# Scatter windows per pair of batches, a float32r lookup table and one tile in eight looked up on the matmul engine, in a graph-convolution kernel

## The chip, the core and the metric

The kernel runs on one core of a Trainium2 chip. A core has five engines with queues of their own: TensorE (PE in the rows, its weight loads PEld), VectorE (DVE), ScalarE (ACT), GpSimd (POOL) and SyncE (SP). The metric is the device time of one execution in microseconds (us); of the kernel before the median of three runs counts. The trace comes from a further execution; its span runs from the first to the last instruction.

## The reference, cut to what matters

There are 12,500 nodes with 32 features (8 scalars `s`, 8 vectors `v` of three) and 400,000 edges, sorted by destination. Each edge takes the row of its source node, weighs it with a matrix that a small network makes of the edge's own 32 features, and adds the result to its destination node.

```python
h = jax.nn.relu(edge_feat @ W1 + b1)
w = (h @ W2 + b2).reshape(e, 4, MUL, MUL)
w_000, w_011, w_101, w_110 = (w[:, 0], w[:, 1], w[:, 2], w[:, 3])
s_e = s[src]
v_e = v[src]
m0 = ALPHA * (jnp.einsum('ei,eio->eo', s_e * sh0[:, None], w_000) + C110 * jnp.einsum('eim,em,eio->eo', v_e, sh1, w_110))
m1 = ALPHA * (jnp.einsum('ei,em,eio->eom', s_e, sh1, w_011) + jnp.einsum('eim,eio->eom', v_e * sh0[:, None, None], w_101))
out0 = jax.ops.segment_sum(m0, dst, num_segments=n)
out1 = jax.ops.segment_sum(m1.reshape(e, MUL * 3), dst, num_segments=n).reshape(n, MUL, 3)
...
x = _layernorm(x + ..., axis=-1)
```

## The kernel before, in words

Edges lie on the 128 partitions. 128 edges are a **tile** (3125 of them), four tiles a **batch** (782), eight batches an **iteration** (98; the last has six batches). Each engine runs through the batches in its own program order, written out by hand, and the engines are held together by counting semaphores; two buffers (`u % 2`) stand behind most tiles. For batch `u`:

- **Source rows.** GpSimd gathers the source rows of a tile from memory by one indirect DMA into `rows` (L390). `rows` has room for eight batches, so the gathers of a batch wait until the batch eight earlier has been read (`scaled`, `prods_done`). Not every tile is gathered: in three batches of an iteration the fourth tile is **picked** instead. The node table lies in SBUF, split in three bf16 pieces `x_high`, `x_mid`, `x_low`. VectorE compares the low bits of the wanted node (`key_row`) with a constant and makes one-hot `masks` (8 groups of 128, L779 and L786, in two halves); TensorE multiplies masks and table pieces into `pick_ps` (8 x 3 bf16 matmuls, L447); VectorE selects by the node's high bits (`multiply_pick` L797, `sum_pick` L806) and writes the row into `rows`.
- **Edge weights.** TensorE makes `hid_ps` of two batches at once (L408), ScalarE applies the bias and relu (L548), TensorE makes `w_ps` (L417, L423).
- **Messages.** VectorE makes `v_sh` and its sum for two batches at once (L727, L739), then for each batch `prod_s` (L732), two products (L744, L754), `sum_s` (L761) and a last product (L764); ScalarE scales the rows (`inputs`, L560).
- **Scatter.** ScalarE makes one-hot marks of each edge's destination within a window of nodes (L567 to L575). TensorE sums the four tiles' messages into four strips of `win_ps` (L434); VectorE sums those over input channels to `win_sum` (L858); TensorE turns the window so that nodes lie on the free axis (L464, `turn_window`); VectorE adds it to `acc` at the batch's first node (L872). In VectorE's order `win_sum` of a batch stands between the two products of the next one.

SyncE loads edge data, source indices and wanted nodes a half iteration ahead. After the last batch `acc` is folded, normalised and stored.

```python
PICK_AT = (6, 9, 11)
...
            for u in (3, 1, 0, 2):
                sp.wait_ge(gathered[u], landed(i, u, TILES))
            load_src(2 * i + 2, 0)
...
def by_dma(i, u, last):
    return tiles(u, last) - is_picked(i, u)
```

Of the kernel before, what the change touches and what calls it, by code (L numbers as in the profile page):

```python
# [6 lines left out]
P = 128  # L7
F32 = mybir.dt.float32
BF16 = mybir.dt.bfloat16
I32 = mybir.dt.int32  # L10
# [6 lines left out]
TILES = 4  # L17
# [3 lines left out]
WINDOW = 64  # L21
NEAR = P // TILES
MARKS = TILES * NEAR + WINDOW
# [35 lines left out]

PICK_T = TILES - 1  # L60
LOWS = 8
KEYS = LOWS * P
PICK_AT = (6, 9, 11)
PICKS = len(PICK_AT)
PICKED_BATCHES = tuple(sorted(b % UNROLL for b in PICK_AT))

PICK_STEPS = {1: (0, 0, 3), 2: (0, 3, 5), 3: (0, 5, 8), 4: (1, 0, 2), 5: (1, 2, 6), 6: (1, 6, 8),
              7: (2, 0, 5), 0: (2, 5, 8)}
# [3 lines left out]
C_EYE, C_NEAR, C_FAR, C_FOLD, C_PIECE, C_LANE, C_ALL = 0, 128, 160, 224, 256, 259, 260  # L72
# [12 lines left out]
def build(nc, x_rows, x_cols, x_table, src, pick_keys, pick_src, dst, dst_first, first_cols, dst_rows, feat,  # L85
          sh, w1, b1,
          w2, b2, self_in_w, consts, key_consts, high_consts, out, n_tiles):
    n_nodes = out.shape[0]
    n_batches = -(-n_tiles // TILES)
    padded = first_cols.shape[1]  # L90
    n_iters = -(-n_batches // UNROLL)
    tail = n_batches - UNROLL * (n_iters - 1)
    tail_tiles = n_tiles - TILES * (n_batches - 1)
# [3 lines left out]
    assert n_iters >= 4 and n_steps >= 4 and tail >= 2 and tail % 2 == 0 and 1 <= tail_tiles <= TILES  # L97
# [3 lines left out]
    picks = PICKS * (n_iters - 1)  # L101
    assert UNROLL == 8 and LOAD <= tail <= PICK_AT[0] and pick_src.shape[1] == picks
    assert pick_keys.shape[1] == (picks + 1) * P
# [3 lines left out]
    with ExitStack() as ctx:  # L107
# [27 lines left out]
        lane_first = sb("lane_first", [P, padded], I32)  # L135
# [9 lines left out]

        x_high = sb("x_high", [P, LOWS, highs, ROW], BF16)
        x_mid = sb("x_mid", [P, LOWS, highs, ROW], BF16)
        x_low = sb("x_low", [P, LOWS, highs, ROW], BF16)
        key_const = sb("key_const", [P, LOWS, P], I16)
# [4 lines left out]
        node_slot = [sb(f"node_slot{j}", [P, P], I16) for j in range(PICKS)]  # L154
        key_row = sb("key_row", [P, P], I16)
# [3 lines left out]
        hidden = [sb(f"hidden{s}", [P, 2, P]) for s in range(2)]  # L159
# [38 lines left out]
        nodes_in = [sem(f"nodes_in{j}") for j in range(PICKS)]  # L198
        keys_found = sem("keys_found")
        masks_built = sem("masks_built")  # L200
# [56 lines left out]

        def tiles(u, last):

            return tail_tiles if last and u == tail - 1 else TILES  # L260

        def is_picked(i, u):

            return u in PICKED_BATCHES and (u == PICK_AT[0] or not isinstance(i, int) or i > 0)

        def landed(i, u, n):

            if u not in PICKED_BATCHES:
                return 64 * i + 16 * n
            return 48 * i + (48 if u == PICK_AT[0] else 64)  # L270

        def pick_for(i, u):

            return PICKS * i + {6: 1, 1: -1, 3: 0}[u]

        def by_dma(i, u, last):

            return tiles(u, last) - is_picked(i, u)
# [11 lines left out]
        def _(sp):  # L290
# [22 lines left out]
            for to, what in ((key_const[:, :, :].rearrange("p a e -> p (a e)"), key_consts),  # L313
                             (high_const[:, :], high_consts), (pick_nodes[:, :], pick_src)):
                sp.dma_start(to, what).then_inc(picks_in, 16)

            def load_nodes_of(k, j):

                sp.dma_start(node_slot[j][:, :], pick_keys[:, bass.ds((k - 1) * P, P)].broadcast_to([P, P])
                             ).then_inc(nodes_in[j], 16)  # L320

            load_nodes_of(1, 0)


# [10 lines left out]
            def step(i, first, more):  # L335
# [4 lines left out]
                load_nodes_of(PICKS * i + 2, 1)  # L340
                load_nodes_of(PICKS * i + 3, 2)
# [5 lines left out]
                load_nodes_of(PICKS * i + 4, 0)  # L347
                if more or tail > LOAD:
                    for u in (6, 4, 5, 7):
# [718 lines left out]
```

## Time and profile before

| | |
|---|---|
| median of three runs | 3613.55 us (3611.54 to 3614.96) |
| the profiled execution: own time, span | 3610.75 us, 3608.9 us |
| granted TensorE clock, mean | 0.997 of full |
| busy share: TensorE, VectorE, ScalarE, GpSimd | 93%, 91%, 61%, 75% |
| gathers (indirect DMAs) | 2834, mean 0.955 us of GpSimd |
| DMA | 35 GB/s mean over the span |

A share of busy time does not say by itself which engine sets the pace: a busy time leaves out what an engine spends between two instructions, and matmuls overlap one another. What an engine waits for, and how far apart its instructions start, is read from the timeline and the waits.

### The profile page before, as it was taken

To read this page: it belongs to the slowest core of one execution; us is meant where nothing else is said; L and a number is where in the kernel's file an instruction comes from. 1 tells how busy PE (TensorE), PEld (TensorE's weight loads), DVE (VectorE), ACT (ScalarE), POOL (GpSimd) and SP (SyncE) were. 2 spreads that over 40 slices of the span, in tenths; PEclk is the share of its full clock that TensorE was granted. 3 is DMA by queue.
4 is the path that set the end of the run, shared out by engine and by line. 5 is a ranking of instruction groups with operands and counts; after the bars stand their busy time and mean duration, and the time that the engine had idled before them with its cause. 6 is when DMAs were issued, how large, how long until landed. Compare 5 with 4: busy or idle time off the path is not lost.

```text
span 3608.9 us, 99732 instructions
## 1 busy us (share of the span) xinstructions
PE 3355.1 (93%) x25837; PEld 1689.0 (47%) x25837; DVE 3281.4 (91%) x7777; ACT 2185.4 (61%) x8626; POOL 2706.5 (75%) x2838
## 2 busy tenths in 40 slices
PE   5999999999999999999999999999999999999997
PEld 2444444444444444444444444444444444444443
DVE  7999999999999999999999999999999999999997
ACT  4656666666666666666666666666666666666665
POOL 7777777777777777777777777777777777777774
PEclk9999999999999999999999999999999999999999
DMA  4111111111111111111111111111111111111111
GB/s 115 33 33 32 33 32 33 32 33 32 33 32 33 32 33 32 33 32 33 32 33 32 33 32 33 32 33 32 33 32 32 30 32 33 32 33 32 33 33 38
DMA packets 222633, 125.40 MB, mean 35 GB/s; under 512 B 147743, under 2 KB 196852, under 8 KB 222196
## 3 DMA queue, kind: packets, MB, share of 16 engines
q0 software_dynamic: 90688, 46.61, 9.9%
q1 hardware_dynamic: 131924, 78.55, 8.4%
q8 instruction: 8, 0.13, 0.0%
q14 instruction: 13, 0.11, 0.0%
HBM read 123.32 MB, written 1.60 MB: 35 GB/s over the span
## 4 chain that ended last, share of the span: by engine, by line
PE 26%; DVE 22%; POOL 21%; issue 19%; DMA 5%; DVEq 5%; ACT 1%; POOLq 1%; SPq 0%; ACTq 0%
POOL rows L390 21%; PE pick_ps L447 14%; DVE win_sum L858 6%; DMA rows<-x_rows_dram,src_slot 4%; DVE prod L754 4%; PE hid_ps L408 3%; PE w_ps L423 3%; DVEq L864 3%; DVE prod L744 3%; PE win_ps L434 3%; DVE sum_s L761 2%; DVE prod_s L732 2%; PE win_ps L464 2%; DVE inputs L739 1%; DVE rows L806 1%
## 5 line engine op out<-in xcount | busy, mean ns | idle before, releaser
L390 POOL DMA_INDIRECT rows<-x_rows_dram,src_slot x2834 | 2706.3, 955 | 867.5 <-issue 789.5
L560 ACT ACTIVATE inputs<-rows,sh_slot 128x32 f32<-128x32 f32 x3125 | 744.7, 310 | 678.4 <-DVE rows L806 432.8
L423 PE MATMUL w_ps<-w_sb,hidden 64*128 64x256 f32 x6250 | 805.1, 377 | 0.1
L548 ACT ACTIVATE hidden<-hid_ps,b_sb 128x256 f32<-128x256 f32 x782 | 363.3, 465 | 721.2 <-PE hid_ps L408 720.7
L447 PE MATMUL pick_ps<-x_high,masks 128*128 128x384 bf16 (+1 forms) x2328 | 775.1, 333 | 0.1
L447 PE MATMUL pick_ps<-x_low,masks 128*128 128x384 bf16 (+1 forms) x2328 | 767.1, 330 | 0.0
L447 PE MATMUL pick_ps<-x_mid,masks 128*128 128x384 bf16 (+1 forms) x2328 | 767.1, 330 | 0.0
L744 DVE TENSOR_TENSOR prod<-w_ps,inputs 128x768 f32<-128x768 f32 x782 | 740.1, 946 | 0.0
L567 ACT ACTIVATE dist<-cst,dst_sb 128x32 f32<-128x32 f32 x3125 | 738.6, 310 | 0.0
L434 PE MATMUL win_ps<-prod,onehot 128*32 128x360 f32 x6250 | 636.7, 478 | 10.9 <-DVE prod L764 6.8
L423 PEld LDWEIGHTS w_ps<-w_sb,hidden 64*128 64x128 f32 x6250 | 603.2, 189 | 61.7 <-ACT hidden L548 0.9
L754 DVE TENSOR_TENSOR prod<-w_ps,inputs 128x512 f32<-128x512 f32 x782 | 531.4, 680 | 0.0
L408 PE MATMUL hid_ps<-feat_slot,w_sb 128*64 128x256 f32 x3128 | 425.2, 393 | 29.1 <-DVE b_pieces L689 29.1
L464 PE MATMUL win_ps<-onehot,win_sum 128*40 128x64 f32 x1564 | 230.5, 229 | 201.6 <-DVE win_sum L858 192.1
L858 DVE TENSOR_REDUCE win_sum<-win_ps 128x40 f32<-128x360 f32 x782 | 408.3, 522 | 2.7 <-PE win_ps L434 2.5
L464 PEld LDWEIGHTS win_ps<-onehot,win_sum 128*40 128x40 f32 x1564 | 141.1, 115 | 458.0 <-DVE win_sum L858 409.5
L575 ACT ACTIVATE onehot<-dist,one_col 128x192 f32<-128x192 f32 x782 | 344.4, 440 | 1.1 <-PE win_ps L464 1.1
L732 DVE TENSOR_TENSOR prod_s<-w_ps,rows 128x256 f32<-128x256 f32 x782 | 326.8, 418 | 4.4
L761 DVE TENSOR_REDUCE sum_s<-prod_s 128x32 f32<-128x256 f32 x782 | 318.9, 408 | 0.0
L447 PEld LDWEIGHTS pick_ps<-x_high,masks 128*128 128x128 bf16 x2328 | 226.2, 97 | 178.8 <-issue 1.6
L417 PE MATMUL w_ps<-b_pieces,ones 64*128 64x512 bf16 x1563 | 305.5, 387 | 1.5 <-issue 1.5
L447 PEld LDWEIGHTS pick_ps<-x_low,masks 128*128 128x128 bf16 x2328 | 228.0, 98 | 159.0 <-issue 0.6
(68 smaller groups left out, 2283.0 us busy)
## 6 DMA issues: line engine op xcount, KB each, us to landing
feat_slot<-feat_dram SPq DMA_DIRECT2D x196, 256.0 KB
rows<-x_rows_dram,src_slot POOLq DMA_INDIRECT x2834
node_slot<-pick_keys_dram SPq DMA_DIRECT2D x292, 32.0 KB
sh_slot<-sh_dram SPq DMA_DIRECT2D x196, 32.0 KB
src_slot<-src_dram SPq DMA_DIRECT2D x196, 8.0 KB
y_sb<-x_table_dram SPq DMA_DIRECT2D x1, 1664.0 KB, 11.5
dst_sb<-dst_dram SPq DMA_DIRECT2D x1, 1568.0 KB, 6.4
first_sb<-dst_first_dram SPq DMA_DIRECT2D x1, 1568.0 KB, 10.8
```

The source lines that it names most:

```text
L390: pool.indirect_dma_start(out=rows[:, u, t, :], out_offset=None, in_=x_rows, in_offset=bass.IndirectOffsetOnAxis(ap=src_slot[u // LOAD][:, ...
L408: mm = pe.matmul(hid_ps[half:half + HALF, :, t % 2, :], w1_sb[:, t, :], feat_slot[slot][:, at:at + 2 * P], start=True, stop=True)
L423: mm = pe.matmul(w_ps[u % 2][:, t, :], hidden[u % 2][at:at + HALF, t % 2, :], w2_sb[at:at + HALF, :], start=False, stop=t % 2 == 1 or t == ...
L434: mm = pe.matmul(win_ps[at:at + NEAR, u % 2, 0:PRODS], hot[:, at:at + NEAR], terms[:, t, :, :, :].rearrange("e b i o -> e (b i o)"), start ...
L447: mm = pe.matmul(pick_ps[:, 0:some * ROW], masks[j][:, low, :], table[:, low, 0:some, :].rearrange("p h c -> p (h c)"), start=low == 0 and ...
L464: pe.matmul(win_ps[at:at + SUMS, u % 2, TURN_COL:TURN_COL + WINDOW], win_sum[u % 2][0:k, :], onehot[u % 2][0:k, TILES * NEAR:MARKS], start ...
L560: op = act.activation(inputs[:, u % 2, t, 0:ROW], rows[:, u, t, :], ACT.Copy, scale=sh_slot[u // LOAD][:, u % LOAD, t, 0:1])
L567: act.activation(dist[:, t * NEAR:(t + 1) * NEAR], cst[:, C_NEAR:C_NEAR + NEAR], ACT.Abs, bias=neg_local[:, bass.ds((UNROLL * i + u) * TIL ...
L732: dve.tensor_tensor(prod_s[:, 0:n, :, :], w[:, :, W011:W_ALL].rearrange("p t (o i) -> p t o i", o=MUL), r[:, :, S_COL:ROW].unsqueeze(2).br ...
L744: dve.tensor_tensor(p[:, :, 0:3, 0:MUL, :], w[:, :, W101:W000].rearrange("p t (i o) -> p t i o", o=MUL).unsqueeze(2) .broadcast_to([P, n, ...
L754: dve.tensor_tensor(p[:, :, 3:BLOCKS, 0:MUL, :], w[:, :, W000:W011].rearrange("p t (b i o) -> p t b i o", b=2, o=MUL), y[:, :, S_COL:ROW + ...
L858: dve.tensor_reduce(win_sum[u % 2][0:k, :].rearrange("n (b o) -> n b o", b=BLOCKS), win_ps[0:k, u % 2, 0:PRODS].rearrange("n (b i o) -> n ...
```

## The change

1. **Pairs.** Two consecutive batches now have the same tile boundaries: edges are reordered on the host so that each tile of the even batch and the same tile of the odd one lie in one run of 256 sorted edges. The odd batch's scatter adds to the even one's strips in `win_ps`; `win_sum`, turn and `acc` come once a pair, and the window is 96 nodes wide, where it was 64. ScalarE makes the window's marks once a pair, and the relu once a pair over 512 columns.
2. **Table.** Two float32r pieces, `x_high` and `x_low`, take the place of three bf16 ones; the masks are float32r too.
3. **Picks.** The fourth tile of every odd batch is picked (one tile in eight; not in the first two pairs, nor in the last): four an iteration, where it was three. A pick has 8 x 2 matmuls, half of them at the odd step and half at the next even one.
4. **Masks.** VectorE makes half of a pick's masks by comparison (4 of 8 groups); ScalarE makes the other half by |key - constant| (four instructions) and relu(1 - distance) (one).
5. SyncE now waits for `keys_found` before it loads wanted nodes, for two picks by one DMA.

```diff
+F32R = mybir.dt.float32r
-WINDOW = 64
 NEAR = P // TILES
+WINDOW = 3 * NEAR
+PAIRS = UNROLL // 2
-PICK_AT = (6, 9, 11)
-PICKS = len(PICK_AT)
+FREE = 2
+SOME_LOWS = LOWS // 2
...
+            return u % 2 == 1 and (not isinstance(i, int) or i > 0 or u // 2 >= FREE) and not is_last_pair(u, last)
...
-        masks = [sb(f"masks{j}", [P, LOWS, P], BF16) for j in range(PICKS)]
+        masks = [sb(f"masks{s}", [P, LOWS, P], F32R) for s in range(2)]
...
-                load_nodes_of(PICKS * i + 2, 1)
-                load_nodes_of(PICKS * i + 3, 2)
+                sp.wait_ge(keys_found, PAIRS * i + 1)
+                load_nodes_of(PAIRS * i + 4, 1)
                 for u in (3, 1, 0, 2):
                     sp.wait_ge(gathered[u], landed(i, u, TILES))
                 load_src(2 * i + 2, 0)
...
-                    mm = pe.matmul(win_ps[at:at + NEAR, u % 2, 0:PRODS], hot[:, at:at + NEAR],
-                                   terms[:, t, :, :, :].rearrange("e b i o -> e (b i o)"), start=True, stop=True)
+                    mm = pe.matmul(win_ps[at:at + NEAR, v, 0:PRODS], hot[:, mark + at:mark + at + NEAR],
+                                   terms[:, t, :, :, :].rearrange("e b i o -> e (b i o)"),
+                                   start=u % 2 == 0, stop=u % 2 == 1 or t >= n_even)
...
-                    for q, table in enumerate((x_high, x_mid, x_low)):
-                        mm = pe.matmul(pick_ps[:, 0:some * ROW], masks[j][:, low, :],
+                    for q, table in enumerate((x_high, x_low)):
+                        mm = pe.matmul(pick_ps[:, 0:some * ROW], masks[s][:, low, :],
                                        table[:, low, 0:some, :].rearrange("p h c -> p (h c)"),
...
-                        if not slow and (not first or u > 0):
-                            turn_window(i, u - 1)
+                        if not slow and u % 2 == 0 and (not first or u > 0):
+                            turn_window(i, u - 2)
...
+            def key_distances(k, s):
+
+                act.wait_ge(keys_found, k)
+                for low in range(SOME_LOWS):
+                    op = act.activation(key_distance[:, low, :], key_row[s][:, :], ACT.Abs,
+                                        bias=minus_key[:, low:low + 1])
+                op.then_inc(key_distances_done, 1)
+
+            def distant_masks(k, s):
+
+                act.wait_ge(key_distances_done, k)
+                at_least(act, picked, k - 2)
+                act.activation(masks[s][:, SOME_LOWS:LOWS, :], key_distance[:, :, :], ACT.Relu, bias=one_col[:, 0:1],
+                               scale=-1.0).then_inc(distant_masks_built, 1)
...
+            def compare_keys(k, s):
+
                 dve.wait_ge(keys_found, k)
-                mask_half(j, 0)
+                at_least(dve, picked, k - 2)
+                dve.tensor_tensor(masks[s][:, 0:SOME_LOWS, :],
+                                  key_row[s][:, :].unsqueeze(1).broadcast_to([P, SOME_LOWS, P]),
+                                  key_const[:, :, :], ALU.is_equal).then_inc(keys_compared, 1)
...
             def picks_before(i, u, first, last):
+                w = u // 2
+                if u % 2 == 1 and (not first or w > 0) and (not last or w == 0):
+                    multiply_pick(PAIRS * i + w)
...
+                w = u // 2
+                if u % 2 == 1 and (not first or w > 0) and (not last or w == 0):
+                    sum_pick(i + (u + 2) // UNROLL, PAIRS * i + w, (u + 2) % UNROLL)
+                if u % 2 == 1 and not last:
+                    k = PAIRS * i + w + 2
+                    if w % 2 == 0:
+                        dve.wait_ge(nodes_in[w // 2], 16 * i + 16)
+                    find_keys(node_slot[w // 2][:, w % 2, :], k, w % 2)
+                    compare_keys(k, w % 2)
```

GpSimd's queue, second half of an iteration (batches 4 to 7; `x4` is four gathers in a row), before:

```order
L390 DMA rows<-x_rows_dram,src_slot 128x32 x4
L82 REGISTER_ALU
L390 DMA rows<-x_rows_dram,src_slot 128x32 x4
L82 REGISTER_ALU
L390 DMA rows<-x_rows_dram,src_slot 128x32 x3
L82 REGISTER_ALU
L390 DMA rows<-x_rows_dram,src_slot 128x32 x4
```

The same four batches on GpSimd's queue now:

```order
L411 DMA rows<-x_rows_dram,src_slot 128x32 x4
L90 REGISTER_ALU
L411 DMA rows<-x_rows_dram,src_slot 128x32 x3
L90 REGISTER_ALU
L411 DMA rows<-x_rows_dram,src_slot 128x32 x4
L90 REGISTER_ALU
L411 DMA rows<-x_rows_dram,src_slot 128x32 x3
```

Each pair of batches now has 4 + 3 gathers; an iteration had 29 and has 28.

VectorE's queue at an odd batch of the loop (batch 1, with the pick's multiplication ahead of it), before:

```order
L797 TENSOR_TENSOR picked_terms<-pick_ps,is_high 128x416
L732 TENSOR_TENSOR prod_s<-w_ps,rows 128x256
L744 TENSOR_TENSOR prod<-w_ps,inputs 128x4x3x64
L864 ISA
L864 TENSOR_LOAD first_sb
L864 ISA x2
L858 TENSOR_REDUCE win_sum<-win_ps 128x40
L754 TENSOR_TENSOR prod<-w_ps,inputs 128x4x2x64
L761 TENSOR_REDUCE sum_s<-prod_s 128x32
L764 TENSOR_TENSOR prod<-sum_s,sh_slot 128x4x3x8
L872 ISA
L872 TENSOR_TENSOR acc<-acc,win_ps 40x64
```

The same odd batch on VectorE's queue now, up to the next pair's first instruction:

```order
L846 TENSOR_TENSOR picked_terms<-pick_ps,is_high 128x416
L780 TENSOR_TENSOR prod_s<-w_ps,rows 128x256
L792 TENSOR_TENSOR prod<-w_ps,inputs 128x4x3x64
L802 TENSOR_TENSOR prod<-w_ps,inputs 128x4x2x64
L809 TENSOR_REDUCE sum_s<-prod_s 128x32
L812 TENSOR_TENSOR prod<-sum_s,sh_slot 128x4x3x8
L90 ISA
L855 TENSOR_REDUCE rows<-picked_terms 128x32
L832 TENSOR_SCALAR key_row<-node_slot 128x128
L836 REGISTER_ALU
L838 TENSOR_TENSOR masks<-key_row,key_const 128x512
L775 TENSOR_TENSOR v_sh<-rows,sh_slot 128x192
```

`win_sum` and `acc` have left the odd batch; the whole pick (multiply, sum, key, half of the masks) stands in every odd batch.

TensorE's queue at the same odd step, from the edge weights to the first pick matmuls, before:

```order
L417 MATMUL w_ps<-b_pieces,ones 128x512 x2
L420 REGISTER_ALU
L423 MATMUL w_ps<-w_sb,hidden 128x256 x4
L464 MATMUL win_ps<-onehot,win_sum 40x64
L82 REGISTER_ALU
L443 REGISTER_ALU
L447 MATMUL pick_ps<-x_high,masks 128x416
L447 MATMUL pick_ps<-x_mid,masks 128x416
L447 MATMUL pick_ps<-x_low,masks 128x416
```

The same place on TensorE's queue now:

```order
L438 MATMUL w_ps<-b_pieces,ones 128x512 x2
L441 REGISTER_ALU
L444 MATMUL w_ps<-w_sb,hidden 128x256 x4
L467 REGISTER_ALU
L473 MATMUL pick_ps<-x_high,masks 128x416
L473 MATMUL pick_ps<-x_low,masks 128x416
```

The turn is gone from the odd step and stands, 96 wide, in the even one only, ahead of the other half of the pick.

## Rows read from the trace of the kernel before

**Rows 1.** The page's part 1: busy time, share of the span, instructions.

```profile
PE 3355.1 (93%) x25837; PEld 1689.0 (47%) x25837; DVE 3281.4 (91%) x7777; ACT 2185.4 (61%) x8626; POOL 2706.5 (75%) x2838
```

**Rows 2.** Groups by line and form: busy us, mean ns | idle before, releasers.

```profile
L390 POOL DMA_INDIRECT rows<-x_rows_dram,src_slot x2834 | 2706.3, 955 | 867.5 <-issue 789.5 <-ACT inputs L560 51.8 <-DVE prod L754 19.2
```

**Rows 3.** Timeline, GpSimd's gathers and one VectorE row: start, duration, idle before.

```profile
39.89 3.62 DVE L772 TENSOR_TENSOR y_sb<-y_sb,x_high 128x3328 f32<-128x3328 f32 x1
...
40.98 3.35 POOL L390 DMA_INDIRECT rows<-x_rows_dram,src_slot  x1 [0.30 <-issue]
...
51.31 0.94 POOL L390 DMA_INDIRECT rows<-x_rows_dram,src_slot  x1 [0.31 <-issue]
...
3573.36 0.94 POOL L390 DMA_INDIRECT rows<-x_rows_dram,src_slot  x1 [0.30 <-issue]
```

**Rows 4.** Timeline, VectorE: first instruction of two pairs, 28 iterations apart.

```profile
190.34 0.36 DVE L727 TENSOR_TENSOR v_sh<-rows,sh_slot 128x192 f32<-128x192 f32 x1 [0.27 <-DVE rows L806]
...
1191.81 0.36 DVE L727 TENSOR_TENSOR v_sh<-rows,sh_slot 128x192 f32<-128x192 f32 x1 [0.27 <-DVE rows L806]
```

**Rows 5.** Timeline, VectorE, 516 to 526 us: an odd and an even batch.

```profile
516.84 0.59 DVE L797 TENSOR_TENSOR picked_terms<-pick_ps,is_high 128x416 f32<-128x416 f32 x1 [0.39 <-PE pick_ps L447]
517.35 0.41 DVE L732 TENSOR_TENSOR prod_s<-w_ps,rows 128x256 f32<-128x256 f32 x1
...
518.55 0.52 DVE L858 TENSOR_REDUCE win_sum<-win_ps 128x40 f32<-128x360 f32 x1
518.99 0.68 DVE L754 TENSOR_TENSOR prod<-w_ps,inputs 128x512 f32<-128x512 f32 x1
...
520.21 0.21 DVE L872 TENSOR_TENSOR acc<-acc,win_ps 40x64 f32 x1
520.35 0.57 DVE L806 TENSOR_REDUCE rows<-picked_terms 128x32 f32<-128x416 f32 x1
521.05 0.36 DVE L727 TENSOR_TENSOR v_sh<-rows,sh_slot 128x192 f32<-128x192 f32 x1
...
522.81 0.53 DVE L858 TENSOR_REDUCE win_sum<-win_ps 128x40 f32<-128x360 f32 x1
...
524.59 0.23 DVE L872 TENSOR_TENSOR acc<-acc,win_ps 40x64 f32 x1
524.84 0.20 DVE L779 TENSOR_SCALAR key_row<-node_slot 128x128 int16<-128x128 int16 x1
525.07 0.42 DVE L786 TENSOR_TENSOR masks<-key_row,key_const 128x512 bf16<-128x512 int16 x1
```

**Rows 6.** Timeline, TensorE, 514 to 524 us; x8 is eight merged records.

```profile
514.85 0.28 PE L464 MATMUL win_ps<-onehot,win_sum 128*40 128x64 f32 x2
515.06 0.34 PE L447 MATMUL pick_ps<-x_high,masks 128*128 128x384 bf16 x1
...
516.37 0.33 PE L447 MATMUL pick_ps<-x_low,masks 128*128 128x384 bf16 x1
...
519.12 0.30 PE L464 MATMUL win_ps<-onehot,win_sum 128*40 128x64 f32 x2 [0.50 <-DVE win_sum L858]
...
521.07 0.81 PE L434 MATMUL win_ps<-prod,onehot 128*32 128x360 f32 x8
...
522.04 1.03 PE L423 MATMUL w_ps<-w_sb,hidden 64*128 64x256 f32 x8
523.00 1.08 PE L408 MATMUL hid_ps<-feat_slot,w_sb 128*64 128x256 f32 x8
523.92 0.28 PE L464 MATMUL win_ps<-onehot,win_sum 128*40 128x64 f32 x2
```

**Rows 7.** Groups by line and form, as in rows 2.

```profile
L575 ACT ACTIVATE onehot<-dist,one_col 128x192 f32<-128x192 f32 x782 | 344.4, 440 | 1.1 <-PE win_ps L464 1.1
...
L786 DVE TENSOR_TENSOR masks<-key_row,key_const 128x512 bf16<-128x512 int16 x583 | 246.8, 423 | 16.1
```

More of the change, by code:

```diff
@@ L450, in pick @@
-                if low_1 == LOWS:
+                                       start=low == 0 and q == 0, stop=low == LOWS - 1 and q == 1)
+                if low == LOWS - 1:
                     mm.then_inc(picked, 1)
             def pick_part(i, u, first, last):
-                j, low_0, low_1 = PICK_STEPS[u]
-                if u == 0 and not first:
-                    pick(PICKS * i, j, low_0, low_1)
-                if u > 0 and not last:
-                    pick(PICKS * i + j + 1, j, low_0, low_1)
@@ L460, in turn_window @@
-            def turn_window(i, u, n=TILES):
-                at, k = u % 2 * HALF, lanes(n)
-                pe.wait_ge(win_summed, UNROLL * i + u + 1)
-                pe.matmul(win_ps[at:at + SUMS, u % 2, TURN_COL:TURN_COL + WINDOW], win_sum[u % 2][0:k, :],
-                          onehot[u % 2][0:k, TILES * NEAR:MARKS], start=True, stop=True).then_inc(win_turned, 1)
+                r, w = PAIRS * i + u // 2, u // 2
+                if u % 2 == 0 and (not first or w > 0) and (not last or w == 0):
+                    pick(r, w % 2, range(SOME_LOWS, LOWS))
@@ new lines, in pick_part @@
+                if u % 2 == 1 and not last:
+                    pick(r + 1, (w + 1) % 2, range(0, SOME_LOWS))
+            def turn_window(i, u, n=TILES):
+                v = u // 2 % 2
+                at, k = v * HALF, lanes(n)
+                pe.wait_ge(win_summed, PAIRS * i + u // 2 + 1)
+                pe.matmul(win_ps[at:at + SUMS, v, TURN_COL:TURN_COL + WINDOW], win_sum[v][0:k, :],
+                          onehot[v][0:k, TURN_AT:ODD_AT], start=True, stop=True).then_inc(win_turned, 1)
@@ L488, in step @@
                         else:
-                            scatter(i, u, tiles(u, last))
+                            scatter(i, u, tiles(u, last), tiles(u + 1 - u % 2, last))
                 iterations(pe, step)
                 if not slow:
-                    turn_window(n_iters - 1, tail - 1, tail_tiles)
+                    turn_window(n_iters - 1, tail - 2, tiles(tail - 2, True))
             pe.wait_ge(consts_in, 16 * 6)
@@ L581, in step @@
                         more = not last or u + 1 < tail
-                        if more:
+                        if more and u % 2 == 1:
                             relu(i, u + 1)
@@ L705, in _, with messages @@
                 op0=ALU.mult, op1=ALU.add).then_inc(fold_weights, 1)
-            def messages(i, u, n, first_of, between):
+            def messages(i, u, n, last, first_of, between):
                 g = UNROLL * i + u
@@ L843, in find_highs @@
                 dve.wait_ge(highs_found, 1)
-                some = picks // PICKS
+                some = picks // HIGH_PARTS
                 for at in range(0, picks, some):
@@ L916, in step @@
                         if before and slow:
-                            accumulate_slow(i, u - 1, TILES)
-                        elif before:
-                            accumulate(i, u - 1, node)
+                            accumulate_slow(i, u - 1, tiles(u - 1, last))
+                        elif summed:
+                            accumulate(i, u - 2, node)
                         picks_after(i, u, first, last)
@@ L1001, in layouts, with in_pairs @@
     sh = np.pad(sh, ((0, pad), (0, 0)))
+    def in_pairs(a):
+        return np.ascontiguousarray(a.reshape(batches // 2, TILES, 2, P, -1).swapaxes(1, 2).reshape(a.shape))
+    src, dst, feat, sh = (in_pairs(a) for a in (src, dst, feat, sh))
     iters = -(-(-(-e // BATCH)) // UNROLL)
-    picked = [UNROLL * i + b for i in range(iters - 1) for b in PICK_AT] + [UNROLL * (iters - 1) + PICK_AT[0]]
-    pick_src = np.ascontiguousarray(src.reshape(batches, TILES, P)[picked, PICK_T])
+    picks = -(-e // (2 * BATCH)) - 1 - FREE
+    pick_src = np.ascontiguousarray(src.reshape(batches, TILES, P)[2 * FREE + 1:2 * (FREE + picks):2, PICK_T])
+    pick_keys = np.pad(pick_src, ((0, PAIRS * iters + 1 - picks), (0, 0)))
+    group_first = dst.reshape(batches // 2, 2, TILES, P)[:, 0, :, 0]
     highs = -(-n // KEYS)
```

272 lines of the change are left out of this document (133 added, 139 removed).

## The prediction, made before the changed kernel ran

> **What bounds the kernel now.** The page's busy shares come first: TensorE 93%, VectorE 91%, GpSimd only 75% [rows 1]. By these GpSimd is the least suspect of the three. The group of its gathers says otherwise: 2834 gathers of 0.955 us leave 867.5 us of idle time, and nearly all of it stands before gathers as "issue", that is with nothing waited for [rows 2]. The timeline shows what that is: a gather takes 0.94 us, and 0.30 us go by before the next [rows 3]. From the 33rd gather, at 51.31 us, to the last, at 3573.36, lie 2801 steps of 1.2574 us on average [rows 3]. So GpSimd's queue issues one gather after another from beginning to end, and an iteration of 29 gathers takes it 36.46 us. After the last gather 35.5 of the span's 3608.9 us are left.
>
> Then VectorE. It begins late, when GpSimd is most of eight batches ahead. Between 190.34 and 1191.81 us lie 28 iterations, 35.77 us each [rows 4]: faster than the gathers come, and ahead of the first instruction of these pairs the idle time is ended by VectorE's own `sum_pick`, not by a landing. In this stretch VectorE works at its own pace and catches up 0.7 us an iteration; after that it can only follow the gathers. So two engines are within 2% of one another, and GpSimd is the slower one: its 36.46 us an iteration make the span.
>
> **What the change takes from GpSimd.** 388 tiles are picked instead of 291: 4 for each of 97 iterations, where it was 3. The gathers fall by 97 to 2737. 97 x 1.2574 = 122.0 us. A pair of batches takes GpSimd 7 x 1.2574 = 8.80 us. The gain is whole only if the other engines do a pair in less.
>
> **VectorE's pair**, by the starts in rows 5, which come from the stretch in which it ran at its own pace. Even batch: `v_sh` to `win_sum` 1.76, `win_sum` to `acc` 1.78, `acc` 0.25 and an estimated 0.03 for the 32 columns more: 3.82 us. Then the pick's multiplication, 0.51, after a wait that I price below. Odd batch: 1.20 from `prod_s` to where `win_sum` was, then 1.22 from the second product to where `acc` was. `win_sum` (0.44) and `acc` (0.14) are gone. `sum_pick` is 0.57; the row's 0.70 to `v_sh` has in it that `v_sh` waits for its result, and key and masks now cover this. `key_row` 0.23. The comparison of 512 elements took 0.423 us with 16-bit operands [rows 7]; now it writes 32-bit values. The nearest row with 512 32-bit elements is the second product, 0.68 [rows 5]. I take 0.68 and keep 0.42 as the lower end. Sum without the wait: 7.55 + 0.68 = 8.23 us (7.97 at the lower end).
>
> By the Trainium skill, VectorE: DVE Perf Modes, What auto-detection actually checks, a two-source operation runs at two elements a cycle only if every tensor is 16-bit; this speaks against the change, as half the masks would cost nearly what whole ones did. By the 16-bit row four picks would take 1.7 us of comparison an iteration, by the rule about 2.7, against 2.5 for three picks now.
>
> **The wait for a pick.** Half of its matmuls now stand behind the turn in the even step. TensorE starts a turn 0.57 us after `win_sum` starts (518.55 [rows 5] to 519.12 [rows 6]), so 2.33 after `v_sh`; its own work is done by then (below). From turn to first pick matmul 0.21, and 0.05 for the wider window; nine matmuls of 384 bf16 columns start 0.164 us apart (515.06 to 516.37), and 0.47 after the last start VectorE multiplies (516.84) [rows 5, 6]. Eight matmuls of the same price end the wait at 2.33 + 0.26 + 7 x 0.164 + 0.47 = 4.21 us; VectorE is there at 3.82 and waits 0.39, as it does now. The pair is 8.62 us (8.36 with the cheap comparison), against GpSimd's 8.80. GpSimd stays the bound, by 0.18 us of 8.8.
>
> **The unknown price** is the float32r matmul, which no row shows. From below it is the bf16 row, 0.164 us for 384 columns. From above it is the float32 one: four tiles of 256 columns, two of them side by side, take 0.96 us (522.04 to 523.00) [rows 6], so 0.48 for 256 and 0.72 for 384. I take the lower end, as a pick's operands are cut to float32r pieces ahead of time so that one product is enough.
>
> The Trainium skill, FP8 and Floating Point Precision, TensorE Precision Notes, says that true float32 takes four passes through the array, and that a reduced-precision float32 is read as four bytes and truncated. By that rule a matmul of 384 columns is near 0.16 us and the sum stands; by the float32 row it would be the second rival below.
>
> **TensorE's pair**, by rows 6: scatter to `hid_ps` (with the edge weights between) 1.93 each batch, `hid_ps` 0.92 a pair, turn 0.26, sixteen pick matmuls 2.6, about 0.2 of gaps: 7.9 us of 8.80. Before it made three times 24 matmuls an iteration, now four times 16. It is idle ahead of the turn, as now (0.50 at 519.12).
>
> **What is added at no cost.** ScalarE is busy 2185.4 us, 5.6 us a pair [rows 1]. It gets four instructions of 128 columns and one of 512; one of 192 columns took 0.44 [rows 7], which bounds them at 1.8 and, in proportion, 1.2. That is 8.6 us at most before the relu and the marks that it saves: under 8.80, but with less room. They stand behind the marks of the even and of the odd batch, half a pair before TensorE asks for them. If that cover were gone, the scatter behind them would be late, and a late `win_sum` with it. SyncE's new wait for `keys_found` has the loads of the next source indices behind it, for which GpSimd waits; the key is found about 0.9 us after the message that SyncE waits for already, and it matters only while GpSimd is a full eight batches ahead: 0 to 5 us in all, taken as 0.
>
> **Start and end.** At the start GpSimd's gather at 40.98 took 3.35 us, under VectorE's 3.62 us subtraction [rows 3]. One of two such subtractions goes and the other comes in four parts; but VectorE starts its first pair some 3 us later (it prepares 388 picks), and the ninth batch's gathers wait for it. I estimate 0, within 4 either way. The end keeps its 35 us.
>
> **Sum.** 3610.75 - 122.0 = 3488.8 us for an execution like the profiled one, whose own time is 2.8 below the median of the runs. I forecast 3490.
>
> **Rivals.**
> - *VectorE becomes the bound* (chance 0.14). The margin is 0.18 us a pair. With VectorE's first pair at some 46 us, 32 after the start of its last, and 2 outside the span, the time is 80 + 390 x pair. A pair over 8.74 decides; 8.85 gives 3532, 9.0 gives 3590. For it: the wait for the pick hangs on one chain (`win_sum`, turn, eight matmuls). Against: the same chain now ends in the same wait of 0.39 [rows 5].
> - *float32r takes more than one pass* (0.11). This ends on the other side: where a pick matmul costs 0.22 us, the wait grows by 0.43, the pair is 9.05 and the time that of before. At two passes, 0.33, TensorE binds: 3.86 + 0.92 + 0.26 + 16 x 0.328 + 0.2 = 10.5 a pair, 4175 us; at the float32 price, 6600. For it: the operands are four bytes. Against: the cutting into pieces.
> - *Comparisons hold up GpSimd* (slower, 0.03). A gather under a subtraction lasted 3.35 instead of 0.94 [rows 3], and the wide comparisons come to 388 x 0.68 = 264 us. If all of that stopped GpSimd, the time would be some 3710. Against: 583 comparisons of 0.423 come to 247 us, and all gathers together are only 2834 x 0.015 = 43 us over the 0.94 of an undisturbed one [rows 2, 3]. By the Trainium skill, SBUF — State Buffer, the port pair that VectorE and GpSimd share is locked for a whole instruction; the subtraction's row agrees.
> - *No difference* (0.03): a pair of 9.0 to 9.1. *Faster still*, under 3474 (0.03): shorter comparisons free the gathers of their 43 us.
>
> **How the numbers follow.** The likeliest case, GpSimd bound with 97 gathers less, has 0.66 and 3474 to 3502 (start, end, SyncE, disturbed gathers). Faster by over 0.2% (7 us, about what a measurement of this kernel can tell from no change): 0.66 + 0.14 + 0.03 = 0.83; within it 0.03; slower 0.11 + 0.03 = 0.14. The range leaves out the slower and equal cases and the extremes: 3474 to 3590.
>
> **What would show it.** Right: 2737 gathers still 1.25 us apart with "issue" before them; first instructions of pairs that wait for landings in the later part; an early stretch with pairs of 8.4 to 8.7 us; pick matmuls 0.16 apart; comparisons of 0.68; a wait of 0.4 before the multiplication. Wrong: gathers that wait for `prods_done` throughout, pick matmuls 0.22 us or more apart, a pair over 8.8, or marks on ScalarE for which scatters wait.

## The result and the profile after

| kernel | median, us | ratio to before, 95% interval |
|---|---|---|
| before | 3612.73 (3611.54 to 3614.96, 4 runs) | |
| changed | 3490.01 (3489.1 to 3490.33, 4 runs) | 0.9659 (0.9642 to 0.9676) |

The changed kernel is 3.4% faster, and the median is the predicted one. The way to it is not: GpSimd, which the prediction kept as the bound, is no longer the engine that sets the pace, and it was luck that two misses of 16 us each cancel.

The page's busy shares, first. GpSimd's is as unremarkable as in [rows 1]; TensorE and VectorE are at 95% and 89%.

```profile
PE 3327.8 (95%) x24279; PEld 2055.1 (59%) x24279; DVE 3111.4 (89%) x7095; ACT 2711.8 (78%) x9783; POOL 2595.4 (74%) x2741
```

Next the chain that ended last, by engine (part 4 of the page). It runs through VectorE, "issue" and TensorE; landings of DMAs have 0% of it.

```profile
DVE 47%; issue 24%; PE 22%; DVEq 6%; DMA 0%; SPq 0%; ACT 0%; ACTq 0%
```

The group of gathers, as in [rows 2]: 97 fewer, each a little shorter, and still "issue" before nearly all of them. By this row alone GpSimd would still be called the bound.

```profile
L411 POOL DMA_INDIRECT rows<-x_rows_dram,src_slot x2737 | 2595.2, 948 | 840.9 <-issue 800.1 <-ACT inputs L588 26.2 <-DMA src_slot<-src_dram 7.9
```

Then GpSimd's gathers and VectorE's first instruction of a pair (`v_sh`, now L775) on the timeline: start, duration, idle before. The first and last row bound the stretch from the 33rd gather to the last. The four between are, for the first pair of an iteration, its last gather and its `v_sh`, twice, 70 iterations apart.

```profile
51.28 1.34 POOL L411 DMA_INDIRECT rows<-x_rows_dram,src_slot  x1 [0.30 <-issue]
...
864.08 0.94 POOL L411 DMA_INDIRECT rows<-x_rows_dram,src_slot  x1 [0.30 <-issue]
...
886.36 0.36 DVE L775 TENSOR_TENSOR v_sh<-rows,sh_slot 128x192 f32<-128x192 f32 x1 [0.25 <-issue]
...
3315.54 0.94 POOL L411 DMA_INDIRECT rows<-x_rows_dram,src_slot  x1 [0.30 <-issue]
...
3337.82 0.36 DVE L775 TENSOR_TENSOR v_sh<-rows,sh_slot 128x192 f32<-128x192 f32 x1 [0.24 <-issue]
...
3435.64 0.95 POOL L411 DMA_INDIRECT rows<-x_rows_dram,src_slot  x1 [0.30 <-issue]
```

Three readings. The 33rd gather stands where it stood (51.28; 51.31 in [rows 3]). The 2704 steps after it average (3435.64 - 51.28) / 2704 = 1.2516 us, where it was 1.2574: 15.7 us saved beside the 97 gathers. And behind the last gather lie 51.7 us of the span of 3487.3, where it was 35.5: 16.1 us lost. The four rows in the middle say why: `v_sh` starts 22.28 us after its pair's last gather at both places. VectorE never catches up, and it doesn't wait for a landing, as the group of `v_sh` shows: all its idle time is "issue".

```profile
L775 DVE TENSOR_TENSOR v_sh<-rows,sh_slot 128x192 f32<-128x192 f32 x390 | 137.7, 353 | 24.0 <-issue 23.9
```

Both engines take (3337.82 - 886.36) / 70 = 35.02 us an iteration, 8.755 a pair.

What VectorE does in such a pair (answering to [rows 5]; the last row begins the next pair):

```profile
2006.96 0.36 DVE L775 TENSOR_TENSOR v_sh<-rows,sh_slot 128x192 f32<-128x192 f32 x1 [0.24 <-issue]
...
2008.72 0.52 DVE L892 TENSOR_REDUCE win_sum<-win_ps 128x40 f32<-128x360 f32 x1
...
2010.49 0.26 DVE L907 TENSOR_TENSOR acc<-acc,win_ps 40x96 f32 x1
2011.41 0.59 DVE L846 TENSOR_TENSOR picked_terms<-pick_ps,is_high 128x416 f32<-128x416 f32 x1 [0.66 <-PE pick_ps L473]
...
2014.82 0.18 DVE L832 TENSOR_SCALAR key_row<-node_slot 128x128 int16<-128x128 int16 x1
2015.04 0.69 DVE L838 TENSOR_TENSOR masks<-key_row,key_const 128x512 fp32r<-128x512 int16 x1
2015.65 0.35 DVE L775 TENSOR_TENSOR v_sh<-rows,sh_slot 128x192 f32<-128x192 f32 x1
```

And TensorE in the same pair (answering to [rows 6]): turn, eight matmuls of the pick's second half, scatter; then the first half of the next pick, scatter, the hidden layer, and the next turn.

```profile
2009.30 0.36 PE L491 MATMUL win_ps<-onehot,win_sum 128*40 128x96 f32 x2 [0.52 <-DVE win_sum L892]
2009.59 0.44 PE L473 MATMUL pick_ps<-x_high,masks 128*128 128x384 f32 x1
2009.87 0.34 PE L473 MATMUL pick_ps<-x_low,masks 128*128 128x384 f32 x1
2010.05 0.34 PE L473 MATMUL pick_ps<-x_high,masks 128*128 128x384 f32 x1
...
2010.93 0.33 PE L473 MATMUL pick_ps<-x_low,masks 128*128 128x384 f32 x1
2011.19 0.81 PE L457 MATMUL win_ps<-prod,onehot 128*32 128x360 f32 x8
...
2013.12 0.46 PE L473 MATMUL pick_ps<-x_high,masks 128*128 128x416 f32 x1
...
2014.79 0.81 PE L457 MATMUL win_ps<-prod,onehot 128*32 128x360 f32 x8
...
2016.71 1.08 PE L429 MATMUL hid_ps<-feat_slot,w_sb 128*64 128x256 f32 x8
2017.97 0.36 PE L491 MATMUL win_ps<-onehot,win_sum 128*40 128x96 f32 x2 [0.17 <-DVE win_sum L892]
```

From turn to turn 8.67 us pass, and TensorE is idle for 0.17 of them. VectorE waits 0.66 for the pick. Over the whole run (us in total, times, longest):

```profile
DVE picked_terms L846 <- PE pick_ps L473: 273.2, 388, 1.2
...
PE win_ps L491 <- DVE win_sum L892: 102.6, 385, 0.6
```

Each waits for the other once a pair: the turn for `win_sum`, the multiplication for the eight matmuls behind the turn. That is a loop of two engines with hardly any slack, and 8.67 us a pair with about 0.3 more at an iteration's end make the 35.02. But 28 undisturbed gathers, of 0.944 us with 0.305 between them, make 34.97. The two paces are less than 0.2% apart, so the profile alone doesn't prove which of them leads.

### The profile page after: what moved, and what is told of

Its sections match the earlier page's. It is cut to its first block, busy times and chain, and to the rows that moved or that the text cites. A ratio compares the mean times of both kernels' runs of the same rounds, so it can differ in the third digit from the quotient of the medians.

```text
span 3487.3 us, 94837 instructions
## 1 busy us (share of the span) xinstructions
PE 3327.8 (95%) x24279; PEld 2055.1 (59%) x24279; DVE 3111.4 (89%) x7095; ACT 2711.8 (78%) x9783; POOL 2595.4 (74%) x2741
## 4 chain that ended last, share of the span: by engine, by line
DVE 47%; issue 24%; PE 22%; DVEq 6%; DMA 0%; SPq 0%; ACT 0%; ACTq 0%
PE pick_ps L473 18%; DVE prod L792 12%; DVE prod L802 7%; DVE win_sum L892 6%; DVE prod_s L780 6%; PE win_ps L491 4%; DVE sum_s L809 4%; DVE inputs L787 3%; DVE v_sh L775 3%; DVE key_row L832 2%; DVEq L898 1%; DVEq L90 1%; DVE rows L855 1%; DVE picked_terms L846 1%; DVEq L846 1%
## 5 line engine op out<-in xcount | busy, mean ns | idle before, releaser
L473 PE MATMUL pick_ps<-x_high,masks 128*128 128x384 f32 (+1 forms) x3104 | 1144.9, 369 | 0.0
L473 PE MATMUL pick_ps<-x_low,masks 128*128 128x384 f32 (+1 forms) x3104 | 1056.5, 340 | 0.0
L792 DVE TENSOR_TENSOR prod<-w_ps,inputs 128x768 f32<-128x768 f32 (+1 forms) x782 | 740.1, 946 | 0.0
L473 PEld LDWEIGHTS pick_ps<-x_high,masks 128*128 128x128 f32 x3104 | 581.7, 187 | 185.4 <-issue 128.9
L473 PEld LDWEIGHTS pick_ps<-x_low,masks 128*128 128x128 f32 x3104 | 584.9, 188 | 2.1
L802 DVE TENSOR_TENSOR prod<-w_ps,inputs 128x512 f32<-128x512 f32 (+1 forms) x782 | 530.6, 679 | 0.0
L615 ACT ACTIVATE key_distance<-key_row,minus_key 128x128 bf16<-128x128 int16 x1552 | 489.8, 386 | 7.1 <-DVE key_row L832 7.1
L846 DVE TENSOR_TENSOR picked_terms<-pick_ps,is_high 128x416 f32<-128x416 f32 x388 | 229.5, 591 | 273.2 <-PE pick_ps L473 273.2
L608 ACT ACTIVATE onehot<-dist,one_col 128x224 f32<-128x224 f32 (+1 forms) x782 | 334.6, 428 | 0.0
L780 DVE TENSOR_TENSOR prod_s<-w_ps,rows 128x256 f32<-128x256 f32 (+1 forms) x782 | 324.5, 415 | 0.3 <-PE w_ps L444 0.2
L809 DVE TENSOR_REDUCE sum_s<-prod_s 128x32 f32<-128x256 f32 (+1 forms) x782 | 318.1, 407 | 0.0
```

Source lines behind the costliest of these rows:

```text
L473: mm = pe.matmul(pick_ps[:, 0:some * ROW], masks[s][:, low, :], table[:, low, 0:some, :].rearrange("p h c -> p (h c)"), start=low == 0 and ...
L615: op = act.activation(key_distance[:, low, :], key_row[s][:, :], ACT.Abs, bias=minus_key[:, low:low + 1])
L780: dve.tensor_tensor(prod_s[:, 0:n, :, :], w[:, :, W011:W_ALL].rearrange("p t (o i) -> p t o i", o=MUL), r[:, :, S_COL:ROW].unsqueeze(2).br ...
L792: dve.tensor_tensor(p[:, :, 0:3, 0:MUL, :], w[:, :, W101:W000].rearrange("p t (i o) -> p t i o", o=MUL).unsqueeze(2) .broadcast_to([P, n, ...
L802: dve.tensor_tensor(p[:, :, 3:BLOCKS, 0:MUL, :], w[:, :, W000:W011].rearrange("p t (b i o) -> p t b i o", b=2, o=MUL), y[:, :, S_COL:ROW + ...
L809: dve.tensor_reduce(sum_s[:, 0:n, :], prod_s[:, 0:n, :, :], AX_X, ALU.add).then_inc(sum_s_done, 1)
```

## The experiments

Theory G is the prediction's: the gathers set the pace. Theory L: the loop between VectorE and TensorE does, and GpSimd only runs close to it. Ratios are to the kernel of before, each with its 95% interval.

**One gather less an iteration.** The fourth tile of batch 0 is no longer fetched; the waits on landings count one less.

```diff
-            return tiles(u, last) - is_picked(i, u, last)
+            left_out = u == 0 and (not isinstance(i, int) or i > 0)
+            return tiles(u, last) - is_picked(i, u, last) - left_out
```

> In each of 97 iterations one gather is left out (the fourth tile of the even batch 0 keeps old rows, so that tile's messages are not the reference's); everything else stays. Theory G, the prediction's: GpSimd's gathers set the pace, 27 of 1.251 us an iteration instead of 28, so 97 x 1.251 = 121 us less: 3368 us. Theory L: the loop between VectorE and TensorE (window sum, turn, second half of the pick, the pick's multiplication, window sum) sets it at 35.02 us an iteration, and GpSimd, whose 28 undisturbed gathers take 34.97, only seems to: 3487 to 3491 us, gathers that now show real waits, and VectorE as far behind them as before or further.

Measured: 3499.07 us, 0.9686 (0.967 to 0.9702). The 121 us of theory G didn't come; the kernel got 9 us slower. The group of gathers (count, busy us and mean ns, idle before with what ended it):

```profile
L414 POOL DMA_INDIRECT rows<-x_rows_dram,src_slot x2640 | 2529.6, 958 | 915.4 <-issue 787.1 <-DMA src_slot<-src_dram 64.8 <-ACT inputs L591 43.7
```

GpSimd now waits for source indices and for rows to be read, both of which follow VectorE. So in the changed kernel GpSimd doesn't lead. The 9 us more were not foreseen: between 500 and 3300 us a pair takes 8.782 on average where it took 8.755, which over 391 pairs makes 10.6. VectorE's own instructions got longer: `key_row` from 189 to 202 ns and `v_sh` from 353 to 362 by the means of their groups, together 0.022 of the 0.027 us a pair. The longer ones lie at certain places beside a gather: the 63 `key_row` that began 0.5 to 0.8 us after a gather's start took 281 ns on average, the others 186. So gathers seem to hold up VectorE here; this is argued and not shown.

**One gather more an iteration.** Batch 0 gathers a fifth tile into a spare buffer.

```diff
+            again = u == 0 and (not isinstance(i, int) or i > 0)
-            return tiles(u, last) - is_picked(i, u, last)
+            return tiles(u, last) - is_picked(i, u, last) + again
...
-                            out=rows[:, u, t, :], out_offset=None, in_=x_rows,
+                            out=rows[:, u, t, :] if t < TILES else spare[:, :], out_offset=None, in_=x_rows,
```

> In each of 97 iterations batch 0 gathers one tile more, into a buffer that nobody reads; everything else stays. Theory G: 97 x 1.251 = 121 us more, 3611 us. Theory L: the loop of 35.02 us an iteration now has 1.2 us to spare against 29 gathers of 1.25, so VectorE catches up to about 3 us behind the gathers and the stretch after the last gather falls from 51.7 to 35.5: 51.3 + 2801 x 1.25 + 35.5 + 1.8 = 3590 us.

Measured: 3603.35 us, 0.9973 (0.9962 to 0.9984), between the two forecasts. GpSimd binds here. The last gather, and one of VectorE's waits (us in total, times, longest):

```profile
3566.82 0.94 POOL L415 DMA_INDIRECT rows<-x_rows_dram,src_slot  x1 [0.30 <-issue]
```

```profile
DVE v_sh L779 <- DMA rows<-x_rows_dram,src_slot: 85.2, 66, 2.7
```

Behind that gather lie 34.9 us of the span of 3601.8: VectorE did catch up, as theory L says, and waits for landings: the distance from the last gather of an iteration's first pair to that pair's `v_sh` falls from 22.5 us to 2.6 in 16 iterations and then stays between 2.5 and 3.7. The 13 us over the forecast are in the gathers, 1.2552 us apart instead of 1.25. (TensorE's granted clock was 0.984 in this run and 0.995 to 0.999 in the others' profiled executions; TensorE doesn't bind here.) With the 29 gathers of before, everything else of the change is worth 0.3%.

**Masks all by VectorE.** Edit 4 is undone; a pick's eight groups are compared at once.

```diff
-SOME_LOWS = LOWS // 2
+SOME_LOWS = LOWS
...
-                        if not last and u % 2 == 0:
-                            key_distances(PAIRS * i + u // 2 + 1, (u // 2 + 1) % 2)
-                        if not last and u % 2 == 1:
-                            distant_masks(PAIRS * i + u // 2 + 1, (u // 2 + 1) % 2)
```

> ScalarE makes no masks; VectorE compares all 1024 elements of a pick in one instruction. By the products (0.68 for 512 elements, 0.95 for 768) that is 0.54 us more a pair. Theory L: the loop has no slack, 8.755 + 0.54 = 9.30 us a pair, 80 + 390 x 9.30 = 3707 us, slower than the kernel of before. Theory G with the prediction's slack of 0.18 in VectorE: 8.62 + 0.54 = 9.16, 80 + 390 x 9.16 = 3652 us.

Measured: 3665.01 us, 1.0145 (1.0128 to 1.0162): slower than before. A pair takes 9.206 us (mean from 500 to 3300 us), 0.45 more: the loop has no slack, as theory L says, though my forecast of 3707 put the 0.54 on top of a mean that has the iteration's end in it; here all four pairs are 9.21 (8.67 + 0.54), and the end adds nothing (the "issue" ahead of `v_sh`, 24.0 us in the changed kernel, is 0.2 in all here). 80 + 390 x 9.206 is 3670. By the size alone theory G's 3652 is the nearer; that gathers don't lead is for the first experiment to show. What the gathers do here is new. VectorE's comparison and the gather beside it:

```profile
2005.24 1.23 DVE L830 TENSOR_TENSOR masks<-key_row,key_const 128x1024 fp32r<-128x1024 int16 x1
...
2005.87 1.42 POOL L410 DMA_INDIRECT rows<-x_rows_dram,src_slot  x1 [0.30 <-issue]
```

The gather takes 1.42 instead of 0.94, 0.48 more. The comparison ends at 2006.47, which is 0.60 after the gather's start. Of the 2691 gathers behind 70 us 385 lie so, each of them longer, by 0.465 on average: 178.9 us, which is all that the gathers of this run take over 0.944 each. A gather seems to reach for something 0.12 us after its start, and to stand until VectorE's instruction is over. In each of the 385 the comparison had begun before the gather; that this is a condition is shown by the next run. And seven gathers of 1.249 plus 0.465 are 9.21, VectorE's pair: GpSimd, faster by nature, is held to VectorE's pace once a pair, and no wait in the profile tells of it. In the changed kernel the same is seen small: its gathers' excess behind 70 us, 6.8 us, lies almost whole on those that start under `v_sh`, `key_row` or the comparison. It is 0.07 us an iteration, enough to take up the 0.05 by which 28 undisturbed gathers are faster than VectorE's 35.02; so GpSimd keeps its distance although, after 70 us, no gap before a gather is over 0.33 us.

**The turn after the pick.** TensorE's order alone: the pick's second half stands ahead of the turn, to open the loop.

```diff
+                        pick_part(i, u, first, last)
                         if not slow and u % 2 == 0 and (not first or u > 0):
                             turn_window(i, u - 2)
-                        pick_part(i, u, first, last)
```

> TensorE's order alone is changed: in the even step the pick's second half stands ahead of the turn. Theory L: the pick no longer hangs on the window sum, the multiplication's wait of 0.7 us goes, the turn comes some 0.9 us later and the accumulation waits about 0.3 for it; the loop falls to TensorE's own 8.5 us a pair, under GpSimd's 8.743, so VectorE catches up from 22 us behind the gathers to about 3, and GpSimd binds at 1.249 a gather: 51.3 + 2704 x 1.249 + 35.5 + 1.8 = 3466 us. Theory G: the gathers set the pace already, and a wait of VectorE is not on the path: 3490 us, gathers 1.251 apart and VectorE 22 us behind at the end.

Measured: 3514.31 us, 0.9724 (0.9708 to 0.9741): 24 us slower than the changed kernel, where both theories had no loss. Groups of gathers, of the multiplication and of `v_sh`:

```profile
L411 POOL DMA_INDIRECT rows<-x_rows_dram,src_slot x2737 | 2641.2, 965 | 841.0 <-issue 738.7 <-ACT inputs L588 59.1 <-DVE prod L802 36.4
...
L846 DVE TENSOR_TENSOR picked_terms<-pick_ps,is_high 128x416 f32<-128x416 f32 x388 | 229.6, 592 | 6.1
L775 DVE TENSOR_TENSOR v_sh<-rows,sh_slot 128x192 f32<-128x192 f32 x390 | 141.2, 362 | 192.2 <-DMA rows<-x_rows_dram,src_slot 183.8 <-issue 6.4
```

The loop is open: the multiplication's 273 us of waiting are 6, `v_sh` waits for landings, the same distance falls from 24.0 us to 3.3 in 16 iterations, and after the last gather (3481.81) 33.9 us are left. So far as theory L had it. But now that GpSimd leads, its gathers are 965 ns instead of 948. One of them, with VectorE beside it:

```profile
2012.71 0.69 DVE L838 TENSOR_TENSOR masks<-key_row,key_const 128x512 fp32r<-128x512 int16 x1
...
2012.90 1.33 POOL L411 DMA_INDIRECT rows<-x_rows_dram,src_slot  x1 [0.30 <-issue]
```

The comparison ends at 2013.40, 0.50 after the gather's start, and the gather is 0.39 longer: again the end less 0.12. Over the run gathers that were under the comparison at that moment took some 43 us more than 0.944 each, those under `v_sh` some 9, all others together 1. Being under it is not enough. Where the comparison had begun at least 0.05 us before the gather (125 gathers), the gather was longer by what was left of it at 0.12 us, to within 0.02 us; 72 of the 76 whose comparison began later, up to 0.12 us after the gather's start, took no longer than usual. In the changed kernel 62 of 64 comparisons that ran 0.12 us after a gather's start had begun behind that start, and none of the 62 held its gather. So comparisons that held up gathers for 0.8 us in all while VectorE led cost the pace once GpSimd leads.

**Masks of one tensor.** The same order, and the comparison in a form with one tensor in SBUF.

```diff
-                dve.tensor_tensor(masks[s][:, 0:SOME_LOWS, :],
-                                  key_row[s][:, :].unsqueeze(1).broadcast_to([P, SOME_LOWS, P]),
-                                  key_const[:, :, :], ALU.is_equal).then_inc(keys_compared, 1)
+                for low in range(SOME_LOWS):
+                    op = dve.tensor_scalar(masks[s][:, low, :], key_row[s][:, :], key_const[:, low:low + 1], None,
+                                           ALU.is_equal)
+                op.then_inc(keys_compared, 1)
```

> The turn stands after the pick's second half, as in the run before, and VectorE's one comparison of 512 elements with two tensors in SBUF becomes four of 128 elements, each of one tensor with a number per partition. Theory H: a gather that starts under a VectorE instruction with both tensors in SBUF is held until that instruction ends; with one tensor and 32-bit results it is not. Then the 43 us that comparisons added to gathers go, those of v_sh (9 us) stay, GpSimd still binds: 51.3 + 2704 x 1.253 + 37 = 3476 us. Rival: any VectorE instruction at that moment holds a gather, or VectorE, some 0.1 us longer a pair, matters: 3510 to 3530 us.

Measured: 3476.05 us, 0.9619 (0.9603 to 0.9635), the forecast of theory H, and less than either kernel: 14 us under the changed one's median. The groups of gathers and comparisons:

```profile
L411 POOL DMA_INDIRECT rows<-x_rows_dram,src_slot x2737 | 2604.6, 952 | 842.2 <-issue 747.5 <-ACT inputs L588 52.4 <-DVE prod L802 35.4
...
L839 DVE TENSOR_SCALAR masks<-key_row,key_const 128x128 fp32r<-128x128 int16 x1556 | 360.2, 311 | 13.9
```

Gathers under the comparisons now give 2 to 4 us of excess instead of 43 (by how a gather under two instructions is counted), those under `v_sh` 7 to 9, about as before. It isn't only that each of the four is shorter: of 89 gathers under a comparison that had begun at least 0.05 us before them, and under no `v_sh`, 67 took no longer than usual. VectorE works 0.2 to 0.4 us longer a pair (four times 311 ns, overlapping, took 0.93 at one pair, the one instruction 0.69) and it costs nothing, since GpSimd leads.

**The other engines alone.** The turn after the pick and three gathers an iteration less.

```diff
-            return tiles(u, last) - is_picked(i, u, last)
+            left_out = u in (0, 2, 4) and (not isinstance(i, int) or i > 0) and not is_last_pair(u, last)
+            return tiles(u, last) - is_picked(i, u, last) - left_out
```

> The turn stands after the pick's second half, and three gathers an iteration are left out (the fourth tiles of batches 0, 2 and 4 keep old rows, so those messages are not the reference's): GpSimd needs some 31.5 us an iteration and cannot bind. This shows the other engines' own pace in that order. Theory L: TensorE's own work of 8.5 us a pair binds, 80 + 390 x 8.5 = 3395 us. Rival: moving the turn only moves the wait (the accumulation, then the scatter), and the pair stays at 8.67 to 8.75: 3460 to 3490 us, so that in the run of the turn alone GpSimd was not what made it slower.

Measured: 3406.36 us, 0.9427 (0.9411 to 0.9443), 8.54 us a pair from 500 to 3300 us: 11 us over theory L's forecast, and far under its rival's. TensorE is busy nearly throughout:

```profile
PE 3320.8 (98%) x24279; PEld 2060.6 (61%) x24279; DVE 3122.8 (92%) x7095; ACT 2711.2 (80%) x9783; POOL 2372.5 (70%) x2451
```

So opening the loop brings the three engines from 8.755 to 8.54, and it was GpSimd that kept the run of the turn alone at 3514.

**The table in bf16.** Edit 2 undone: three pieces and 24 matmuls a pick.

```diff
-                    for q, table in enumerate((x_high, x_low)):
+                    for q, table in enumerate((x_high, x_mid, x_low)):
```

> The changed kernel with the table in three bf16 pieces and bf16 masks again (24 matmuls a pick, 0.164 us apart, in place of 16 that stand 0.175 apart with 0.28 after the first); the split of the table costs some 7 us more at the start. Theory L: TensorE gets 0.75 us more a pair, 8.48 + 0.75 + a wait of 0.1 to 0.2 = 9.35, and the comparison's 0.27 less on VectorE doesn't help: 80 + 7 + 390 x 9.35 = 3733 us. Rival: the loop loses only what lies between turn and multiplication, 12 x 0.164 against 1.6, less the 0.27: 8.755 + 0.1 = 8.86, 3542 us.

Measured: 3702.84 us, 1.0248 (1.0231 to 1.0265); a pair takes 9.29 instead of the 9.35 forecast by theory L, 30 us less over the run; the rival's 3542 is out. TensorE binds. Its page line, and the weight loads of a pick:

```profile
PE 3632.0 (98%) x27383; PEld 1859.0 (50%) x27383; DVE 3025.7 (82%) x7094; ACT 2710.7 (73%) x9783; POOL 2621.0 (71%) x2741
```

```profile
L474 PEld LDWEIGHTS pick_ps<-x_high,masks 128*128 128x128 bf16 x3104 | 302.3, 97 | 343.5 <-issue 129.3
```

Four picks an iteration need the float32r table: without it the change would have lost 90 us.

## Why the prediction was right, and where it wasn't

- **The bound before.** It holds: with 29 gathers, in the run of one more, the time is within 10 us of before although VectorE and TensorE do less.
- **97 gathers less, 122.0 us.** They came off GpSimd's queue, and its pace with them. The start changed by nothing, as said.
- **"GpSimd stays the bound, by 0.18 us of 8.8": this step failed.** Both sides of that margin were mis-sized. GpSimd's pair was taken as 7 x 1.2574 = 8.80, with the hold-ups of before in it; undisturbed it is 7 x 1.249 = 8.743. VectorE's was taken as 8.62 and is 8.755. So the first rival's case holds, by its own point of decision (a pair over 8.74), and its formula gives 80 + 390 x 8.755 = 3494; it had a chance of 0.14. The one gather less is the proof. Of the signs that the prediction named for itself, one failed plainly: no `v_sh` waits for a landing in the later part.
- **VectorE's pair**, term by term. The even batch is 3.8 to the end of `acc`, the comparison 0.69 (0.68 was taken; by the Trainium skill, VectorE: DVE Perf Modes, What auto-detection actually checks, a two-source operation takes two elements a cycle only with 16-bit tensors throughout, and this row agrees, with 0.69 against 0.42 for 16-bit results). Mis-sized was the wait for the pick: 0.70 on average (273.2 us in 388 picks) for 0.39. From `v_sh` to the turn it is 2.34 (2.33 predicted), from turn to pick 0.29 (0.26), from the last matmul to the multiplication 0.48 (0.47); but the seven steps between the matmuls are 1.34 instead of 1.15. And some 0.3 an iteration at its end, 0.08 a pair, were not in the sum. The odd batch was over-priced: from the multiplication to the next `v_sh` it is 4.24, where the sum had 4.41, and this hid part of the miss.
- **The float32r matmul.** 384 columns start 0.175 us apart, and the first after another kind has 0.28 to itself: near the lower end that I took, far under the point of 0.22 where the gain is gone. The second rival is out. By the Trainium skill, FP8 and Floating Point Precision, TensorE Precision Notes, a reduced-precision float32 is read as four bytes and truncated, where true float32 takes four passes; the row agrees, with 0.175 against the 0.72 of the float32 bound.
- **TensorE's pair** was taken as 7.9. From turn to scatter the pick takes 1.60 in the even step and 1.67 in the odd one, 3.27 and not 2.8; the hidden layer 1.0 for 0.92 (in the run of the other engines alone, where the next matmul stands right behind it). That is 8.4 of work, and the idle time ahead of the turn shrank from 0.50 to 0.27 on average (102.6 us in 385 turns).
- **What was added at no cost.** It cost nothing that shows. ScalarE's busy time is 2711.8 us, 6.9 a pair, under the 8.6 that bounded it, and GpSimd waited 7.9 us in all for source indices, where it was 7.1 before.
- **Comparisons that hold up GpSimd.** Here VectorE's instructions hold gathers up for 6.8 us in all, where it was 23.0 in the kernel before (both after 70 us); this is where the 15.7 us come from. The prediction's 43 us for the kernel before are 31 with an undisturbed gather at 0.944 instead of 0.94. The size was small here because the two engines' instructions stood in a fixed place to one another: 379 of 386 comparisons began within 0.4 us behind a gather's start, where they hold nothing. The run of the turn shows the price where the places change.
- **Why 3490 came out all the same.** In the spans: 122.0 of gathers less and 15.7 of shorter ones, less 16.1 that VectorE's lag of 22 us adds at the end, make 121.6, as measured (3608.9 to 3487.3). The forecast had 122.0 and zero twice; that the two it left out are equal is luck. Were GpSimd the bound, undisturbed, the time would have been 51.3 + 2704 x 1.249 + 35.5 + 1.8 = 3466.

## What to carry to other kernels

Before you credit a queue's relief in full, work out the next bound at its undisturbed price and follow the loop between the other engines (who waits for whom once a round); a margin of 2% is no margin when both sides have terms of 0.1 us unmeasured. An engine that shows no waits needn't be the one that leads: look whether the next engine keeps a constant distance to it that is longer than a landing, and take away a little of its work to see. When an order is changed so that another engine leads, price what the follower's instructions do to it.

## What the runs showed of the hardware

- A gather is held by a VectorE instruction with two tensors in SBUF that began before it, at least 0.05 us earlier, until that instruction ends: 1.42 us instead of 0.94 under a comparison that had begun 0.63 before and ended 0.60 after the gather's start, 1.33 under one that ended at 0.50. In the eight traces with a comparison of two tensors 1146 gathers lay so under one, and each was longer by what was left of the comparison 0.12 us after the gather's start, to within 0.02 us. Of 521 whose comparison began later, up to that moment, 491 took no longer than usual. The same comparison with one tensor gave 2 to 4 us of excess in a run instead of 43. None of 834 gathers that began under a product that reads `w_ps` from PSUM was held in the changed kernel; `key_row`, of one 16-bit tensor, gave 2.5 us there. By the Trainium skill, SBUF — State Buffer, Who interferes with whom, a VectorE instruction with two SBUF inputs contends with a GpSimd instruction that reads SBUF; these rows agree. It shows as a longer gather, not as a wait.
- Through such hold-ups two engines with nearly the same pace can fall into step: in the run with all masks on VectorE, 385 gathers, about one a pair, were each held by some 0.47 us.
- A float32r weight load of 128 columns took 187 ns and a bf16 one 97, by the means of their groups; the float32r matmuls of a pick stand 0.175 us apart, 0.01 more than the bf16 ones. The group in the changed kernel:

```profile
L473 PEld LDWEIGHTS pick_ps<-x_high,masks 128*128 128x128 f32 x3104 | 581.7, 187 | 185.4 <-issue 128.9
```
